# Running the first score maxima ahead of the later batches' output and norm in a decoder layer

**Profile.** The page is one execution under the profiler, slowest core; times in us unless marked ns, Lnnn a source line. Parts: engine busy times, 40 slices in busy tenths (PEclk is TensorE's granted clock), DMA queues, the critical chain, the costliest instruction groups (busy, mean ns, idle before and its releaser), DMA issues.

```text
span 662.8 us, 13915 instructions
## 1 busy us (share of the span) xinstructions
PE 552.0 (83%) x5115; PEld 303.4 (46%) x5115; DVE 496.2 (75%) x893; ACT 458.3 (69%) x815; POOL 140.1 (21%) x215
## 2 busy tenths in 40 slices
PE   5788897988777479989889998899989893899992
PEld 3455454545456233333333333233333232799992
DVE  3568889888986996888878887588878744576662
ACT  3888987898853046778678776577767873577750
POOL 5000001000003442230125010230001216222232
PEclk9999998999978779999999999699999987799995
DMA  9930953744766537010641018000000501111113
GB/s 227 251 115 6 194 214 107 160 153 138 217 155 194 89 112 243 2 52 1 144 133 51 2 40 205 32 1 2 2 2 4 191 6 51 40 41 42 42 29 103
DMA packets 31669, 62.89 MB, mean 95 GB/s; under 512 B 4526, under 2 KB 21338, under 8 KB 31156
## 3 DMA queue, kind: packets, MB, share of 16 engines
q0 software_dynamic: 8000, 40.91, 23.5%
q1 hardware_dynamic: 22020, 20.31, 10.5%
q10 hardware_dynamic: 1584, 0.79, 0.4%
HBM read 42.29 MB, written 19.30 MB: 93 GB/s over the span
## 4 chain that ended last, share of the span: by engine, by line
PE 45%; DVE 26%; issue 9%; ACT 9%; DMA 6%; SPq 2%; POOL 1%; DVEq 0%; POOLq 0%; ACTq 0%
DVE smax L1707 12%; PE pair L1102 11%; PE pair L1266 6%; PE pair L1077 6%; PE pair L1032 5%; DVE region_p L1570 4%; PE pair L1254 3%; ACT region_p L1346 3%; DVE region_p L1600 2%; ACT region_p L1434 2%; PE pair L930 2%; PE pair L1276 2%; PE pair L983 2%; DMA region_p<-nmT 1%; DMA region_b<-nmT 1%
## 5 line engine op out<-in xcount | busy, mean ns | idle before, releaser
L1434 ACT ACTIVATE region_p<-pair 128x1024 f32<-128x1024 f32 (+3 forms) x277 | 217.5, 811 | 70.9 <-PE pair L1077 65.5
L1707 DVE TENSOR_REDUCE smax<-pair 128x2 f32<-128x1024 f32 x192 | 225.7, 1219 | 48.5 <-PE pair L1032 47.6
L1570 DVE SCALAR_TENSOR_TENSOR region_p<-region_p 128x1024 int16<-128x1024 int16 (+1 forms) x56 | 68.2, 1219 | 9.8 <-ACT region_p L1332 7.8
L1102 PE MATMUL pair<-region_p,region_b 128*32 128x256 f32 (+1 forms) x832 | 68.7, 403 | 0.2 <-ACT region_p L1441 0.2
L1102 PE MATMUL pair<-region_p 128*32 128x256 f32 (+1 forms) x832 | 66.9, 395 | 0.5 <-ACT region_p L1441 0.4
L1077 PE MATMUL pair<-region_b,region_k 59*128 59x256 bf16 (+1 forms) x416 | 54.7, 273 | 8.5 <-ACT region_p L1434 3.9
L1032 PE MATMUL pair<-region_k,region_b 56*128 56x512 bf16 (+1 forms) x256 | 43.9, 360 | 15.5 <-DVE smax L1707 14.1
L1346 ACT ACTIVATE region_p<-region_p 128x256 f32<-128x256 int16 x128 | 51.6, 418 | 2.3 <-DVE region_p L1570 2.3
L1266 PE MATMUL pair<-region_p 128*128 128x128 f32 x368 | 45.7, 278 | 0.0
L1266 PEld LDWEIGHTS pair<-region_p 128*128 128x128 f32 x368 | 43.8, 195 | 0.0
L916 PE MATMUL pair<-identb,region_p 128*128 128x128 bf16 x256 | 20.6, 226 | 24.8 <-DVE region_p L1600 24.6
(11 more groups left out here) (249 smaller groups left out, 945.4 us busy)
## 6 DMA issues: line engine op xcount, KB each, us to landing
kimg<-region_k SPq DMA_DIRECT2D x56, 200.1 KB
region_k<-kimg POOLq DMA_DIRECT2D x8, 1400.9 KB, 16.7
region_b<-in_mask_Bx1xSxS_ff POOLq DMA_DIRECT2D x12, 800.5 KB, 6.9
region_p<-in_mask_Bx1xSxS_ff POOLq DMA_DIRECT2D x4, 800.5 KB, 13.1
region_k<-in_L_ffn_W POOLq DMA_DIRECT2D x3, 1024.0 KB, 8.4
xdisp<-region_x POOLq DMA_DIRECT2D x1, 2322.0 KB, 19.8
region_b<-in_ctx SPq DMA_DIRECT2D x3, 768.0 KB
xdisp<-region_x POOLq DMA_DIRECT2D x1, 2257.5 KB, 19.1
```

The lines of the kernel that those rows point to most:

```text
L1102: last = pe.matmul(pair[3][32 * h:32 * h + 32, 512 + s % 2 * S:512 + (s % 2 + 1) * S], v_heads[b % 2][0:rows, t, c:c + 32], pT[0:rows, n / ...
L1434: act.activation(pT[0:rows, first // 3 % 2, k:k + size], home[0:rows, 0:size], ACT.Exp).then_inc(expt_made, 1)
L1570: return dve.scalar_tensor_tensor(out_, floor16, 0.0, floor16, ALU.is_lt, ALU.add)
L1707: last = dve.tensor_reduce(units[:, :, c // 3, c % 3], both, AX.X, ALU.max)
```

**Old kernel.**

| what | value |
|---|---|
| time, median of 3 runs | 664.87 us (663.15 to 667.28) |
| the profiled execution's own time | 664.56 us |
| its span | 662.8 us, 13915 instructions |
| TensorE busy | 552.0 us (83%) |
| VectorE busy | 496.2 us (75%) |
| ScalarE busy | 458.3 us (69%) |
| GpSimd busy | 140.1 us (21%) |
| granted TensorE clock, mean | 0.937 of full speed |
| share of the chain that ended last | PE 45%, DVE 26%, issue 9%, ACT 9%, DMA 6% |
| largest line of that chain | VectorE's score maxima, 12% |

**Reference program.**

```
def reference(x, ctx, mask, w_qkv, w_proj, b_proj, wo_w, wo_b, ...):
    # self-attention; fx(v) = trunc(clip(v) * 4096) / 4096
    q, k, v = split(fx(layernorm(x) @ w_qkv.T))              # 16 heads of 64
    attn = fx(softmax(fx(q @ k.T / 8)))
    x = x + fx(fx(attn @ v) @ w_proj.T + b_proj)             # the "output"
    # cross-attention: queries are the second norm itself
    q = layernorm(x)                                         # 16 heads of 8
    w = softmax(q @ ctx.T + mask)                            # 1601 keys
    x = x + relu((w @ ctx) @ wo_w.T + wo_b)
    # experts, two per token
    return x + ffn(layernorm(x), ...)
```

**Patch.** In VectorE's program the output and norm of batches 1 to 3 are taken as one piece of six tiles (`LATER`) and stand behind the first two score maxima: output and statistics ahead of chunk 2, variance ahead of chunk 4, the reciprocal ahead of chunk 5. TensorE projects tile 4 ahead of the transposes of batch 0's queries, tile 5 behind them, and tiles 6 and 7 ahead of chunk 2. GpSimd applies the norm to the six tiles and makes the two subtractions of the split; ScalarE makes its seven casts and copies. The transposes of those queries stand behind chunks 12, 14 and 16. GpSimd issues the load of batch 1's keys only when batch 0's query parts are made. In self-attention the mask probes of all but the last pair of heads stand in the steps of batches 2 and 3 and no longer in those of batches 0 and 1. Counters are renumbered to suit; the last norms keep their steps.

```diff
 OUT_TILES = ((0, S // 128), (S // 128, NT - S // 128), (NT - S // 128, NT))
+LATER = (S // 128, NT)
...
 SLOT = slot_table()
-QUERIES_AT = (9, 11, 13)
+QUERIES_AT = (12, 14, 16)
+OUT_AT, VAR_AT, ROOT_AT = 2, 4, 5
 MAXIMA_AT = 4 * REST // 2 * 2 + 60
...
+        xn_later = xn[:, slice(*LATER), :].rearrange("p t (h a d) -> p (t h) a d", a=2, d=XD)
+
+        def later_rows(p):
+            return qnat_123.rearrange("p t h (a r) -> p (t h) a r", a=2)[:, :, :, 8 * p:8 * p + 8]
+
...
             mask_load(0)
+            pool.wait_ge(qnat_made[0], 5)
             for k in range(2):
...
             pool.memset(qnat_123.rearrange("p t h (a r) -> p (t h) a r", a=2)[:, :, :, KROWS:64], 0.0).then_inc(qpads_made, 1)
-            pool.wait_ge(xn_made, 1 + len(OUT_TILES))
-            xn_later = xn[:, 2:NT, :].rearrange("p t (h a d) -> p (t h) a d", a=2, d=XD)
-            qn_later = qnat_123.rearrange("p t h (a r) -> p (t h) a r", a=2)
-
-            def rows_of(p):
-                return qn_later[:, :, :, 8 * p:8 * p + 8]
-
-            chain.step(pool.tensor_copy(rows_of(0), xn_later))
-            chain.step(pool.tensor_tensor(xn_later, xn_later, rows_of(0), ALU.subtract))
-            pool.tensor_copy(rows_of(3), rows_of(0)).then_inc(qnat_made[1], 1)
-            pool.tensor_copy(rows_of(5), rows_of(0)).then_inc(qnat_made[1], 1)
-            chain.step(pool.tensor_copy(rows_of(1), xn_later))
-            chain.step(pool.tensor_tensor(xn_later, xn_later, rows_of(1), ALU.subtract))
-            pool.tensor_copy(rows_of(4), rows_of(1)).then_inc(qnat_made[1], 1)
-            pool.tensor_copy(rows_of(6), rows_of(1)).then_inc(qnat_made[1], 1)
-            pool.tensor_copy(rows_of(2), xn_later).then_inc(qnat_made[1], 1)
+            pool.wait_ge(rstd_made, 1)
+            for t in range(*LATER):
+                last = pool.tensor_scalar(xn[:, t, :].rearrange("p (h a d) -> p a h d", a=2, d=XD),
+                                          x1[:, t, :].rearrange("p (a h d) -> p a h d", a=2, d=XD),
+                                          meanvar[:, t, 0:1], rstd[:, t:t + 1], ALU.subtract, ALU.mult)
+            last.then_inc(xn_made, 1)
+            pool.wait_ge(xn_made, 3)
+            for n, signal in enumerate((later_high, later_mid)):
+                pool.wait_ge(signal, 1)
+                pool.tensor_tensor(xn_later, xn_later, later_rows(n), ALU.subtract).then_inc(later_rest, 1)
+                pool.wait_ge(later_rest, n + 1)
             split_maxima(0)
-            pool.wait_ge(x1_made, len(OUT_TILES))
+            pool.wait_ge(x1_made, 2)
             mask_load(1)
...
             attn_values(HP - 1, B - 1)
-            project_out(1, (2, 4))
+            project_out(1, (2, 5))
...
             queries_T(0, pair[0])
-            project_out(1, (4, 6))
-            project_out(2, OUT_TILES[2])
+            project_out(1, (5, 6))
...
                 for p in range(LEAD):
+                    if p == OUT_AT:
+                        project_out(2, OUT_TILES[2])
                     pair_of_chunks(p, masked)
...
             queries_move(0)
-            std_of(3, OUT_TILES[1])
-            std_of(4, OUT_TILES[2])
+            std_of(3, LATER)
+            act.wait_ge(xn_made, 3)
+            act.wait_ge(qpads_made, 2)
+            act.activation(later_rows(0), xn_later, ACT.Copy).then_inc(later_high, 1)
+            act.wait_ge(later_high, 1)
+            act.activation(later_rows(3), later_rows(0), ACT.Copy).then_inc(qnat_made[1], 1)
+            act.activation(later_rows(5), later_rows(0), ACT.Copy).then_inc(qnat_made[1], 1)
+            act.wait_ge(later_rest, 1)
+            act.activation(later_rows(1), xn_later, ACT.Copy).then_inc(later_mid, 1)
+            act.wait_ge(later_mid, 1)
+            act.activation(later_rows(4), later_rows(1), ACT.Copy).then_inc(qnat_made[1], 1)
+            act.activation(later_rows(6), later_rows(1), ACT.Copy).then_inc(qnat_made[1], 1)
+            act.wait_ge(later_rest, 2)
+            act.activation(later_rows(2), xn_later, ACT.Copy).then_inc(qnat_made[1], 1)
             for b in range(1, B):
...
-            def layer_norm(n, src, tiles=(0, NT), meanwhile=None):
+            def norm_stats(src, tiles):
+
...
+
+            def norm_var(tiles):
+
...
                 cut_ = slice(*tiles)
-                last = dve.tensor_scalar(var_eps[:, cut_], meanvar[:, cut_, 1], LN_EPS, None, ALU.add)
-                if n == 5:
-                    chain.step(last)
-                    norm_root(tiles)
-                else:
-                    last.then_inc(var_made, 1)
-                    if meanwhile:
-                        meanwhile()
-                    dve.wait_ge(std_made, n if n < 5 else n - 1)
-                    chain.step(dve.reciprocal(rstd[:, cut_], std[:, cut_]))
+                return dve.tensor_scalar(var_eps[:, cut_], meanvar[:, cut_, 1], LN_EPS, None, ALU.add)
+
+            def norm_apply(n, src, tiles):
+
                 for t in range(*tiles):
-                    out_, in_ = xn[:, t, :] if n < 5 else xrow[:, t, 0, 0:D], src[:, t, :]
-                    if n in (2, 3, 4):
+                    out_, in_ = xn[:, t, :] if n < 4 else xrow[:, t, 0, 0:D], src[:, t, :]
+                    if n == 2:
                         out_, in_ = out_.rearrange("p (h a d) -> p a h d", a=2, d=XD), in_.rearrange("p (a h d) -> p a h d", a=2, d=XD)
...
+            def norm_inverse(root, tiles):
+
+                dve.wait_ge(std_made, root)
+                return dve.reciprocal(rstd[:, slice(*tiles)], std[:, slice(*tiles)])
+
+            def layer_norm(n, root, src, tiles=(0, NT), meanwhile=None):
+
+                norm_stats(src, tiles)
+                norm_var(tiles).then_inc(var_made, 1)
+                if meanwhile:
+                    meanwhile()
+                chain.step(norm_inverse(root, tiles))
+                norm_apply(n, src, tiles)
+
...
                         make_qkv(hp, 2)
-                    if b < 2 and not first:
-                        mask_probe(*((HP - 1, 0) if last else (hp - 1, 1)), b)
+                    if b >= 2 and not first and not last:
+                        mask_probe(hp - 1, 1, b - 2)
+                    if b < 2 and last:
+                        mask_probe(HP - 1, 0, b)
                     if b == 2 and last:
...
-            def attention_out(c):
-
-                tiles = slice(*OUT_TILES[c])
-                tokens = slice(128 * tiles.start, 128 * tiles.stop)
-                count = tiles.stop - tiles.start
-                floor16 = qkv16[:, 0, tokens].rearrange("p (t d) -> p t d", t=count)
+            def out_floor(c):
+
+                first, end = OUT_TILES[c]
+                floor16 = qkv16[:, 0, 128 * first:128 * end].rearrange("p (t d) -> p t d", t=end - first)
                 dve.wait_ge(proj_mm, c + 1)
-                chain.step(dve.scalar_tensor_tensor(floor16, out_home[c].rearrange("p (t d) -> p t d", t=count),
-                                                    NUDGE, bproj_fx[:, :].unsqueeze(1).broadcast_to([128, count, D]),
-                                                    ALU.mult, ALU.add))
-                chain.step(truncate(xn[:, tiles, :], floor16))
-                dve.scalar_tensor_tensor(x1[:, tiles, :], xn[:, tiles, :], 1.0 / FXP, x_in[:, tiles, :], ALU.mult,
+                dve.scalar_tensor_tensor(floor16, out_home[c].rearrange("p (t d) -> p t d", t=end - first), NUDGE,
+                                         bproj_fx[:, :].unsqueeze(1).broadcast_to([128, end - first, D]),
+                                         ALU.mult, ALU.add).then_inc(out_moved, 1)
+
+            def out_add(tiles, number):
+
+                first, end = tiles
+                cut_ = slice(first, end)
+                floor16 = qkv16[:, 0, 128 * first:128 * end].rearrange("p (t d) -> p t d", t=end - first)
+                chain.step(truncate(xn[:, cut_, :], floor16))
+                dve.scalar_tensor_tensor(x1[:, cut_, :], xn[:, cut_, :], 1.0 / FXP, x_in[:, cut_, :], ALU.mult,
                                          ALU.add).then_inc(x1_made, 1)
-                dve.wait_ge(x1_made, c + 1)
-                if c:
-                    layer_norm(2 + c, x1, OUT_TILES[c])
-                    return
-                layer_norm(2, x1, OUT_TILES[0], lambda: make_o(HP - 1, B - 1))
+                dve.wait_ge(x1_made, number)
+
+            def out_first():
+
+                tiles = slice(*OUT_TILES[0])
+                out_floor(0)
+                dve.wait_ge(out_moved, 1)
+                out_add(OUT_TILES[0], 1)
+                layer_norm(2, 2, x1, OUT_TILES[0], lambda: make_o(HP - 1, B - 1))
...
-            attention_out(0)
-            attention_out(1)
-            attention_out(2)
+            def out_later(p):
+
+                if p == OUT_AT:
+                    out_floor(1)
+                    out_floor(2)
+                    dve.wait_ge(out_moved, 3)
+                    out_add(LATER, 2)
```

(30 more changed lines are left out.)

**Predicted.** Where the change acts, VectorE and the hand-overs around it were taken to set the pace. About 3.7 us at the seam plus 4 to 5 us in self-attention summed to 8 us, giving 657.0 us, range 651.0 to 664.0.

**Effect.** Run time went down by 0.77%.

| what | before | after |
|---|---|---|
| time, median of 20 runs each | 662.92 us | 658.35 us |
| ratio, 95% interval | | 0.9923 (0.9900 to 0.9946) |
| span of the profiled execution | 662.8 us | 654.9 us |
| VectorE busy | 496.2 us | 493.2 us |
| ScalarE busy | 458.3 us | 463.4 us |

The ratio is a gain of 5.1 us (3.6 to 6.6) on 662.92; it leaves out the slow runs (one after, of 666.65 us), so it is not quite the difference of the two medians, 4.6 us. The forecast was a gain of 7.9 us; its 657.0 us was worked out from the first three runs of before, whose median was 664.87.

The account below looks back on a forecast made before the run.

Parts of the forecast that it names:

- Probes moved into VectorE's waits, 4 to 5 us in self-attention: Self-attention: probes moved into VectorE's 13.4 us of waits give about 1 us for each of five pairs, 4 to 5 us.
- The two gains simply added: Whole kernel: about 3.7 us from the seam and 4 to 5 us from self-attention add to 8 us.
- Two early maxima filling the idle time of 4.16 us: Seam: the first score maximum and a second behind it fill most of VectorE's 4.16 us idle for the projection.
- The first maximum near 212.5, set by batch 0's queries: Seam: the first score maximum needs only batch 0's queries and comes near 212.5 us, where before it followed work ending at 224.04.
- The four first maxima done 3.7 us earlier by the reordering, and this gain kept: Seam: four first maxima done near 225 us instead of 228.6, about 3.7 us gained, and the shorter seam reaches the end.
- The query parts just done by chunk 12: Seam: with the norm's application off VectorE, the split on GpSimd and ScalarE should just be done by chunk 12.
- The cast of 2.27 us, stretched beside GpSimd's key loads: Seam: the 2.27 us cast beside GpSimd's key loads shrinks with these later, but TensorE's tile 4 uses most of that.
- The way to a loss, the ones and the keys landing some 7 us later: Cross-attention's start: ones land some 7 us later, delaying query parts and first maxima: 669 us; slower by over 1% 0.06.

Follow-up runs that it names:

- the other three kernels: The kernel after with the ones rows ahead of batch 0's keys (0.9942 of before), with batch 0's mask clamps on GpSimd (0.9938), or with the later batches' norm on VectorE (0.9882).

**Why the prediction was right in its direction and too large in its sum.**

**Main cause.** The change made the kernel 5.1 us faster (3.6 to 6.6) and not 8, because the main stage of cross-attention starts 4.3 us earlier (243.60 us against 247.91) and the reordered seam, the part of the change between self-attention and that stage, gave next to nothing behind batch 0's queries. Of the 4.3 us, 2.55 lie ahead of VectorE's first cast of those queries (205.26 before, 202.71 after), since self-attention ends earlier. Another 1.87 lie in the casts and subtractions on them, 3.85 us before and 1.98 after: the second cast no longer runs beside the 3.12 us in which GpSimd issues a store of padding. From the end of the last cast to the main stage it took 38.80 us before and 38.91 after. The score maxima in that stretch did come early: the first group's were complete 26.4 us behind the last cast and not 30.5. But VectorE then waited 4.28 us (0.81 before) for chunk 13, behind query parts whose norm GpSimd had been given. With that norm given back to VectorE the wait was 0.59 us and the stretch took 36.50.

**Probes moved into VectorE's waits, 4 to 5 us in self-attention: right, a little small.** Self-attention ended 5.6 us earlier (197.4 to 191.8), and VectorE's waits in it fell from 13.4 to 9.0 us.

**The two gains simply added: this step failed.** It took the end of self-attention for the only clock of the seam. The ones rows, a transfer that VectorE's first cast has to wait for, landed at 202.66 us after and 202.72 before, so of the 5.6 us only 2.55 were left at that cast. And the shorter casts come with either part. With the probes moved alone the main stage started at 243.47, with the seam reordered alone at 244.82, with both at 243.60: 4.4 us, 3.1 us and 4.3 us ahead of before.

**Two early maxima filling the idle time of 4.16 us: this step failed.** In its place VectorE waited 3.79 us for batch 0's mask, ahead of the first maximum. With the probes moved alone, too, it waited 4.20 us for the mask there.

**The first maximum near 212.5, set by batch 0's queries: right for the seam alone, late for the whole.** With the seam reordered alone it came at 211.16, behind the chunk's matmuls as forecast. With self-attention 4 to 5 us shorter as well it was due near 208, and it came at 211.81, set by the clamps of the late mask and not by the chunk's own matmuls, which were done at 208.5. That this lies close to 212.5 is luck. With the clamps moved to GpSimd it came 5.67 us behind the first cast and not 9.10.

**The four first maxima done 3.7 us earlier by the reordering, and this gain kept: half right.** They were done 16.1 us behind the last cast and not 19.5, but none of it was left at the main stage.

**The query parts just done by chunk 12: this step failed.** No time for GpSimd's norm was taken from a row. Its six tiles took 4.68 us, against 1.63 us on VectorE, and five handovers between GpSimd and ScalarE follow. TensorE waited 3.62 us for the parts and VectorE 4.28 us, against 0.81 us before. The first group's maxima were complete at 231.12 (before 239.61), 8.5 us earlier, and of this lead 4.3 us were left at the main stage. With the norm on VectorE the wait was 0.59 us, and from VectorE's reciprocal, which starts that norm, to the main stage it took 1.8 us less.

**The cast of 2.27 us, stretched beside GpSimd's key loads: right that it shrinks, wrong in what stood beside it.** The key loads were issued by 205.08 us before, and the cast started at 206.05, inside the 3.12 us issue of the store behind them (from 205.11). It took 0.29 us after. It shrank with the probes moved alone too, where the key loads had kept their place. Nor did TensorE's projection of tile 4 use this up after the whole change: TensorE waited 2.90 us for the casts. The stretch moved to the mask's first clamp, 2.40 us beside that issue, and 0.99 us for the second clamp without it.

**The way to a loss, the ones and the keys landing some 7 us later: half right.** The ones did become the wait (4.20 us), but they landed no later: the last probe's load and the keys behind it were issued at 175.3 us against 174.4, as the faster self-attention paid back most of the later place.

**What stays open.** The measured gain's interval, 3.6 to 6.6 us, holds the 4.3. Behind the start of the main stage the profiled execution gained another 3.6 us, 3.2 of them near 414 us, between the maxima of the tenth and the eleventh group, where TensorE's granted clock is at its lower level (1.2 GHz) for a while: its mean from 390 to 430 us was 0.87 before and 0.96 after. It was 0.87 with the probes moved alone, 0.83 with them put back, 0.91 with the mask loaded earlier and 0.96 in the other three kernels. Whether the change makes this stretch shorter was not tried. Open, too, is why the device time lies 1.7 to 3.6 us above the core's span with the reordered seam, and 1.7 to 1.8 us before and with the probes moved alone.

**What to carry to other kernels.**

When a stage gets faster, look up what the next stage waits for and whether that moves with it: here a transfer that had landed 2.5 us before it was wanted became the wait. A gain that either of two parts brings (here the casts, 1.9 us) is counted once. Work handed to an idle engine is priced by a row of that engine, and its handovers by the first consumer that needs the result.

**What the runs showed of the hardware.**

- Transfers on other queues share the DMA engines. The ones rows, 75 KB in each of four transfers, landed 24.12 us after their last issue beside two key loads of 1.4 MB, and by 187.5 us, some 8 us after it, when the keys were issued behind them. The Trainium skill, "DMA: Bandwidth & Descriptors", section "Queues, rings and completion order", says that each DMA engine takes turns between the queues that have work for it, a packet at a time; the two landings agree with that.
- VectorE slows beside GpSimd, but not in every instruction. The residual add from SBUF took 3.90 us beside GpSimd's clamps and 0.96 us without, while eight score maxima, read from PSUM, took 9.10 us beside GpSimd's six norms and 9.13 us where VectorE had made those itself. While GpSimd issued a store for 3.12 us, a cast took 2.27 us and a clamp 2.40, and 0.29 and 0.99 without that. The Trainium skill, "GPSIMD Engine Reference", section "Key points", says that GpSimd shares its SBUF interfaces with VectorE, with contention for VectorE instructions in a two-port mode or with two SBUF inputs. The add has two SBUF inputs (f32), and there the trace agrees. The truncation just ahead of it reads SBUF twice as well (int16) and took 0.96 us beside the clamps, as it did without them; there it does not.

TensorE's granted clock fell to its lower level (0.50, 1.2 GHz) right after a wait for a small transfer, and after much the same wait it stayed there for different lengths, with TensorE busy all the while. The wait, before and after:

```profile
417.35 0.40 PE L1077 MATMUL pair<-region_p,region_k 59*128 59x256 bf16 x4 [2.83 <-DMA region_p<-nmT]
```

```profile
412.77 0.40 PE L1084 MATMUL pair<-region_p,region_k 59*128 59x256 bf16 x4 [2.38 <-DMA region_p<-nmT]
```

Read in slices of 2 us, the granted clock was below 1.00 from 418 to 430 us before and from 414 to 418 us after; with the probes moved alone, after a wait of 2.6 us, from 414 to 426 us.
